# Cross-attention in two layers: the bulk loads moved from ScalarE's DMA queue to SyncE's in larger groups, and three key-stack loads merged into one

## The chip, the cores and the metric

The kernel runs on one core of one Trainium2 chip. The metric is the device time in microseconds of one execution. Three runs of the kernel before gave 325.89, 324.51 and 326.14 us, with a median of 325.89 us.

## The reference

Two cross-attention layers follow one another. Each has its own weights, and both attend to the same context. There are 16 batch items, 128 query rows, 128 context rows, width 256, 32 query heads and 8 key/value heads of size 8, all in float32:

```
q = x @ Wq + bq;  k = ctx @ Wk + bk;  v = ctx @ Wv + bv
scores = q k^T / sqrt(8) + mask          # 4 query heads share one key head
out = softmax(scores) v
z = out @ Wo + bo + x
x = (z - mean(z)) * rsqrt(var(z) + 1e-6) * gamma + beta   # the next layer's x
```

The mask that is given is all zeros; the kernel finds that out at run time and takes a branch without the mask.

## The kernel before, in words

The work is cut into 32 units: unit u is layer u // 16 and batch item u % 16. A software pipeline runs over phases t = -3, -2, ..., and every engine has a hand-written loop over t that issues its share of several units in each phase. In phase t TensorE projects unit t+3 (`project`), computes the scores of unit t (`scores`, 8 groups of 4 small matmuls), the transposed scores of an earlier unit (`scoresT`, 8 matmuls), and the products with the values and the output projection of units t-2 and t-3. The calls are interleaved by hand: one group of `scores`, one of `scoresT`, and so on through eight slots.

Float32 accuracy comes from bf16 parts. Queries and keys of a unit are each split into three bf16 parts (GpSimd from unit 2 on, VectorE for units 0 and 1), and a stack of 72 rows for each operand lets one bf16 matmul sum all nine products. The stacks are made by a way through DRAM. For each unit, SyncE's loop does the following in this order (`for t in range(-AHEAD, UNITS + 5)`, L278 on):

- `load_max_rows(t-1)` (L269): 24 KB, the negated row maxima of unit t-1 in three bf16 parts, from 96 rows of SBUF into the last three partitions of the query stack. It waits for VectorE's `max_parts`. The first `scoresT` of unit t-1 is the last slot of phase t, and it waits for this load.
- `store_y(t-4)` in the second layer (L276).
- `load_stacks(t+2)`: the query stack (L256, 72 rows of 8 KB, 576 KB), after the store of its parts has landed (L255) and its ring slot is free, then the key stack (L262) in three loads of 24 rows of 2 KB, one for each copy.
- `store_parts(t+3)`: query parts to DRAM (L241, 192 KB), and in the first layer key parts (L245, three stores of 32 KB).

The bulk inputs stand in SBUF for the whole kernel. x and the context, both transposed, come in 16 loads of 256 KB (`load_inputs`, L228): items 0 and 1 by ScalarE's queue at the start, item 2 by SyncE's, and items 3 to 15 by ScalarE's queue at the end of phases -2 to 10 (`load_later`). `load_later` also brings the bias/gamma/beta rows of each layer (384 KB, phases 0 and 8), x itself for the residual in 8 loads of 256 KB (phases 1, 3, ..., 15), the output weights of each layer (256 KB, phases 2 and 10) and the query weights of layer 1 (256 KB, phase 9).

DMAs that SyncE issues run in queue q1, those of ScalarE in q10.

Of the kernel before, what the change touches and what calls it, by code (L numbers as in the profile page):

```python
# [13 lines left out]
P = 128  # L14
# [14 lines left out]
LAG = 15  # L29
AHEAD = 3  # L30
V_AHEAD = 1
X_GROUP = 2
S_BANKS = 3
MAXT_STEPS, FLIP_STEPS, NORM_STEPS, LN_STEPS = 3, 3, 4, 4
STACK_DMAS = 1 + PARTS
LEAD = KT * D
VW = 4 * HD

# [13 lines left out]
def reads_before(u):  # L52

    return 6 * min(u, BATCH) + 4 * max(u - BATCH, 0)

def need(engine, sem, count):
# [5 lines left out]
def cross_attention(nc, x, inputs, mask, lead, w_q1, w_kv, w_o, rows, out):  # L63
    with ExitStack() as ctx:
# [3 lines left out]
        def sem(name):  # L68
            return ctx.enter_context(nc.semaphore(name))

        def sems(name, count):
            return [sem(f"{name}{n}") for n in range(count)]
# [79 lines left out]
        wq1_loaded = sem("wq1_loaded")  # L152
        wkv_loaded = sem("wkv_loaded")
        bv_loaded = sem("bv_loaded")
        rows_loaded = sems("rows_loaded", LAYERS)
        wo_loaded = sems("wo_loaded", LAYERS)
        masks_loaded = sem("masks_loaded")
        x_loaded = sems("x_loaded", BATCH // X_GROUP)
        inputs_loaded = sems("inputs_loaded", BATCH)
        stacks_loaded = sems("stacks_loaded", RING)  # L160
        q_stored = sems("q_stored", 2)
        k_stored = sems("k_stored", 2)
# [61 lines left out]
        block = ctx.enter_context(nc.Block())  # L224
        rows_d = rows.rearrange("(a n) -> a n", a=LAYERS)

        def load_inputs(engine, b):
            engine.dma_start(in_sb[:, b].rearrange("p a k l -> p (a k l)"),  # L228
                             inputs[:, b].rearrange("p a k l -> p (a k l)")).then_inc(inputs_loaded[b], 16)

        @block.sync
        def _(sp):
            sp.dma_start(lead_sb[:], lead).then_inc(lead_loaded, 16)
            sp.dma_start(wkv_sb[:].rearrange("p k a n -> p (k a n)"), w_kv).then_inc(wkv_loaded, 16)
            sp.dma_start(mask_sb[:].rearrange("p b s -> p (b s)"), mask).then_inc(masks_loaded, 16)
            load_inputs(sp, 2)

            def store_parts(u):
                two = u % 2
                sp.wait_ge(q_split[two], PARTS * (u // 2 + 1))  # L240
                sp.dma_start(q_scratch[u].rearrange("a p n -> p a n"), q_parts[:, two]).then_inc(q_stored[two], 16)  # L241
                if u < BATCH:
                    sp.wait_ge(k_split[two], PARTS * (u // 2 + 1))
                    for part in range(PARTS):
                        sp.dma_start(k_scratch[u, :, :, part].rearrange("a d (h s) -> (a d) h s", h=KV),  # L245
                                     k_parts[:, two, part]).then_inc(k_stored[two], 16)

            def load_stacks(u):
                layer, b = place(u)
                slot, two = u % RING, u % 2  # L250

                need(sp, scoresT_ready, KV * (u - RING + 1))
                if u < RING:
                    sp.wait_ge(k_padded, 1)
                sp.wait_ge(q_stored[two], 16 * (u // 2 + 1))  # L255
                sp.dma_start(q_stack[0:TERM_ROWS, slot].rearrange("p h l -> p (h l)"),  # L256
                             q_scratch[u].rearrange("a (d h) n -> (a d) (h n)", d=HD).unsqueeze(1)
                             .broadcast_to([PARTS * HD, PARTS, HEADS * L])).then_inc(stacks_loaded[slot], 16)
                if layer == 0:
                    sp.wait_ge(k_stored[two], 16 * PARTS * (u // 2 + 1))  # L260
                for of_q in range(PARTS):
                    sp.dma_start(k_stack[of_q * PARTS * HD:(of_q + 1) * PARTS * HD, slot].rearrange("p h l -> p (h l)"),  # L262
                                 k_scratch[b, layer].rearrange("d a n -> (d a) n")).then_inc(stacks_loaded[slot], 16)

            def load_max_rows(u):
                slot, two = u % RING, u % 2
                need(sp, scoresT_ready, KV * (u - RING + 1))
                sp.wait_ge(maxT_step, MAXT_STEPS * (u + 1))
                sp.dma_start(q_stack[TERM_ROWS:STACK_ROWS, slot], max_parts[:, two]).then_inc(max_rows_loaded[two], 16)  # L269

            def store_y(u):
                if u == LAST:
                    sp.wait_ge(last_step, 3)
                else:
                    sp.wait_ge(ln_step, LN_STEPS * (u + 1))
                sp.dma_start(out[u - BATCH], y[:, u % 2]).then_inc(y_left[u % 2], 16)  # L276

            for t in range(-AHEAD, UNITS + 5):  # L278
                if live(t - 1):
                    load_max_rows(t - 1)  # L280
                if BATCH <= t - 4 < UNITS:
                    store_y(t - 4)
                if live(t + 2):
                    load_stacks(t + 2)
                if live(t + AHEAD):
                    store_parts(t + AHEAD)

            for two in range(2):
                sp.wait_ge(y_left[two], 16 * BATCH // 2)
                sp.wait_ge(q_stored[two], 16 * UNITS // 2)  # L290
                sp.wait_ge(k_stored[two], 16 * PARTS * BATCH // 2)

        @block.gpsimd
        def _(pool):
# [42 lines left out]

            def add_bo(u):
                layer, b = place(u)
                if b == 0:  # L340
                    pool.wait_ge(rows_loaded[layer], 16)
                if layer == 0 and b % X_GROUP == 0:
                    pool.wait_ge(x_loaded[b // X_GROUP], 16)
                if layer == 1:
                    pool.wait_ge(ln_step, LN_STEPS * (b + 1))
                need(pool, norm_step, NORM_STEPS * ((u if u < LAST else 0) - 1) + 1)
                nc.gpsimd.tensor_tensor((last_bo if u == LAST else x_bo)[:], x_sb[:, b], rows_sb[:, layer, 0:D],  # L347
                                        ALU.add).then_inc(last_bo_ready if u == LAST else x_bo_ready, 1)
# [26 lines left out]
        def _(act):  # L375
# [53 lines left out]
                                     mask_sb[:].rearrange("p b s -> p (b s)"), ACT.Abs,  # L429
                                     accum_out=mask_sum[:, 0:1]).then_inc(sum_found, 1)  # L430

            def load_later(t):

                if t + 5 < BATCH:
                    load_inputs(act, t + 5)
                if t in (0, 8):
                    layer = t // 8
                    act.dma_start(rows_sb[:, layer],
                                  rows_d[layer:layer + 1, 0:3 * D].partition_broadcast(P)).then_inc(rows_loaded[layer], 16)
                if 0 < t < BATCH and t % X_GROUP == 1:  # L440
                    act.dma_start(x_sb[:, t - 1:t - 1 + X_GROUP],
                                  x[t - 1:t - 1 + X_GROUP].rearrange("b l d -> l b d")).then_inc(x_loaded[t // X_GROUP], 16)
                if t in (2, 10):
                    layer = t // 10
                    act.dma_start(wo_sb[:, layer].rearrange("p k n -> p (k n)"),
                                  w_o[:, layer * LEAD:(layer + 1) * LEAD]).then_inc(wo_loaded[layer], 16)
                if t == 9:
                    act.dma_start(wq1_sb[:], w_q1).then_inc(wq1_loaded, 16)

            act.wait_ge(lead_loaded, 16)  # L450
            nc.scalar.activation(bq_scaled[:], lead_sb[:, LEAD:LEAD + LAYERS * KT], ACT.Copy,
                                 scale=SCALE).then_inc(bias_scaled, 1)
# [1 line left out]
            for t in range(-AHEAD, UNITS):  # L454
                g = KV * t - LAG
                exp(g)
                exp(g + 1)
                if live(t - 1):
                    max_first(t - 1)
                if live(t - 4):  # L460
                    norm(t - 4)
                exp(g + 2)
                if live(t + AHEAD):
                    read_q(t + AHEAD, 0)
                exp(g + 3)
                if live(t + AHEAD):
                    read_q(t + AHEAD, 1)
                exp(g + 4)
                if t + AHEAD < BATCH:
                    read_k(t + AHEAD)  # L470
                if t == -AHEAD:
                    sum_mask()
                    act.wait_ge(sum_found, 1)
                exp(g + 5)
                exp(g + 6)
                exp(g + 7)
                if 0 <= t - 4 < BATCH:
                    copy_yT(t - 4)
                if -AHEAD < t:
                    load_later(t)  # L480

            exp(END_FROM)
            max_first(LAST)
# [173 lines left out]
        def _(pe):  # L657
# [42 lines left out]
            def project(u):  # L700
# [8 lines left out]
                    pe.wait_ge(qk_read, reads_before(u))  # L709
                    need(pe, v_ready, 2 * min(u - 2, BATCH))  # L710
                need(pe, yT_copied, min(u - AHEAD - 4, BATCH))
                if layer == 0:
                    pe.wait_ge(inputs_loaded[b], 16)
                w = (lead_sb if layer == 0 else wq1_sb)[:, 0:LEAD].rearrange("p (k n) -> p k n", k=KT)
                for n in range(KT):
                    for k in range(KT):
# [40 lines left out]
            def project_out(u, t):  # L757
                layer = u // BATCH
                pe.wait_ge(flip_step, FLIP_STEPS * (u + 1))
                if u % BATCH == 0:  # L760
                    pe.wait_ge(wo_loaded[layer], 16)
                if live(t - 1):
                    pe.wait_ge(maxT_step, MAXT_STEPS * t)
                elif u < LAST:
# [131 lines left out]
```

## Time and profile before

| | |
|---|---|
| median of three runs | 325.89 us |
| profiled execution | 325.89 us, its span 324.1 us |
| busy: PE, DVE, ACT, POOL | 288.1, 273.2, 209.3, 191.8 us |
| q1 (SyncE's DMAs) | 31904 packets, 36.19 MB |
| q10 (ScalarE's DMAs) | 5328 packets, 7.67 MB |

The span is the time between the first and the last recorded instruction; the rest of an execution lies around it. Times in a timeline count from the start of the span.
### The profile page before, as it was taken

To read this page: it belongs to the slowest core of one execution; us is meant where nothing else is said; L and a number is where in the kernel's file an instruction comes from. 1 tells how busy PE (TensorE), PEld (TensorE's weight loads), DVE (VectorE), ACT (ScalarE), POOL (GpSimd) and SP (SyncE) were. 2 spreads that over 40 slices of the span, in tenths; PEclk is the share of its full clock that TensorE was granted. 3 is DMA by queue.
4 is the path that set the end of the run, shared out by engine and by line. 5 is a ranking of instruction groups with operands and counts; after the bars stand their busy time and mean duration, and the time that the engine had idled before them with its cause. 6 is when DMAs were issued, how large, how long until landed. Compare 5 with 4: busy or idle time off the path is not lost.

```text
span 324.1 us, 8396 instructions
## 1 busy us (share of the span) xinstructions
PE 288.1 (89%) x2895; PEld 193.9 (60%) x2896; DVE 273.2 (84%) x630; ACT 209.3 (65%) x499; POOL 191.8 (59%) x330
## 2 busy tenths in 40 slices
PE   8358799999899799999999999999999999888870
PEld 5257666777677477766666666666556566544330
DVE  3427758999899789999999999999999999999463
ACT  3602466777577577877777777666676677655830
POOL 7123335677577776776666666666666666444533
PEclk9757789999999999999999999999999999999996
DMA  7668646666655676655454444445444444430000
GB/s 275 159 171 231 163 124 160 182 167 180 171 141 148 174 197 187 165 134 153 116 153 121 118 122 121 133 120 133 127 129 133 120 127 124 114 100 19 20 19 32
DMA packets 37275, 44.42 MB, mean 137 GB/s; under 512 B 13168, under 2 KB 29552, under 8 KB 34800
## 3 DMA queue, kind: packets, MB, share of 16 engines
q1 hardware_dynamic: 31904, 36.19, 42.1%
q10 hardware_dynamic: 5328, 7.67, 8.8%
q8 instruction: 25, 0.41, 0.6%
q14 instruction: 18, 0.15, 0.1%
HBM read 33.10 MB, written 9.96 MB: 133 GB/s over the span
## 4 chain that ended last, share of the span: by engine, by line
PE 37%; DVE 37%; DMA 11%; issue 9%; SPq 3%; POOL 1%; ACT 1%; POOLq 0%; DVEq 0%; ACTq 0%
DVE row_max L511 20%; PE misc_bank L768 8%; DMA q_stack<-max_parts 7%; PE s_bank L668 7%; PE oT_bank L751 6%; PE t_bank L691 6%; DVE o_sb L532 4%; PE qkv_bank L717 4%; DVE attnT L573 3%; DVE z L580 3%; DMA q_scratch<-q_parts 2%; PE qkv_bank L723 2%; DVE recip L538 2%; DVE max_parts L519 2%; PE qkv_bank L727 2%
## 5 line engine op out<-in xcount | busy, mean ns | idle before, releaser
L511 DVE TENSOR_REDUCE row_max<-s_bank 128x4 f32<-128x512 f32 x256 | 168.6, 678 | 24.3 <-PE s_bank L668 22.9
L386 ACT ACTIVATE probs<-t_bank 128x512 f32<-128x512 f32 x247 | 143.1, 603 | 63.5 <-PE t_bank L691 59.8
L668 PE MATMUL s_bank<-k_stack,q_stack 72*128 72x128 bf16 x1024 | 101.2, 223 | 7.6 <-DMA k_stack<-k_scratch 6.2
L668 PEld LDWEIGHTS s_bank<-k_stack,q_stack 72*128 72x128 bf16 x1024 | 75.3, 100 | 51.7 <-issue 18.6
L691 PE MATMUL t_bank<-q_stack,k_stack 75*128 75x512 bf16 x247 | 95.0, 386 | 10.1 <-ACT probs L386 5.4
L315 POOL TENSOR_TENSOR rstd<-var_eps,minus_half 128x1 f32<-128x1 f32 x31 | 17.1, 551 | 51.0 <-DVE var_eps L588 51.0
L324 POOL TENSOR_TENSOR attn<-o_sb,recip 128x256 f32<-128x256 f32 x30 | 18.8, 627 | 38.0 <-DVE recip L538 38.0
L768 PE MATMUL misc_bank<-wo_sb,attnT 128*128 128x256 f32 x124 | 34.1, 397 | 4.6 <-DVE attnT L573 3.9
L204 POOL TENSOR_TENSOR q_rest<-qT,q_parts 128x256 f32<-128x256 f32 x30 | 20.3, 676 | 28.2 <-ACT q_parts L395 28.2
L395 ACT ACTIVATE qT<-qkv_bank,bq_scaled 128x128 f32<-128x128 f32 x60 | 22.2, 371 | 21.3 <-PE qkv_bank L727 19.2
L751 PE MATMUL oT_bank<-probs,v_later 128*32 128x256 f32 x512 | 34.3, 385 | 0.3 <-issue 0.3
L751 PE MATMUL oT_bank<-probs,v_ones 128*32 128x256 f32 x512 | 34.3, 385 | 0.0
L691 PEld LDWEIGHTS t_bank<-q_stack,k_stack 75*128 75x128 bf16 x247 | 24.1, 98 | 16.1 <-ACT probs L386 9.3
L768 PEld LDWEIGHTS misc_bank<-wo_sb,attnT 128*128 128x128 f32 x124 | 21.7, 189 | 13.4 <-DVE attnT L573 10.0
L416 ACT ACTIVATE normed<-z,shift,rstd 128x256 f32<-128x256 f32 x31 | 18.6, 599 | 14.1 <-POOL shift L317 14.0
L532 DVE STREAM_TRANSPOSE o_sb<-oT_bank 128x512 f32<-128x512 f32 x32 | 22.6, 707 | 5.3 <-PE oT_bank L751 5.3
L331 POOL TENSOR_TENSOR scaled<-normed,rows_sb 128x256 f32<-128x256 f32 x31 | 22.6, 729 | 0.7 <-ACT normed L416 0.7
L347 POOL TENSOR_TENSOR x_bo<-x_sb,rows_sb 128x256 f32<-128x256 f32 x31 | 22.8, 736 | 0.0
L395 ACT ACTIVATE q_parts<-qkv_bank,bq_scaled 128x128 bf16<-128x128 f32 x60 | 22.5, 376 | 0.0
L751 PEld LDWEIGHTS oT_bank<-probs,v_later 128*32 128x32 f32 x512 | 13.4, 109 | 14.5 <-issue 8.6
L751 PEld LDWEIGHTS oT_bank<-probs,v_ones 128*32 128x32 f32 x512 | 13.3, 109 | 13.9 <-issue 8.4
L207 POOL TENSOR_TENSOR q_parts<-q_rest,q_parts 128x256 bf16<-128x256 f32 x30 | 20.1, 671 | 2.4
(93 smaller groups left out, 370.7 us busy)
## 6 DMA issues: line engine op xcount, KB each, us to landing
q_stack<-q_scratch SPq DMA_DIRECT2D x32, 576.0 KB
q_scratch<-q_parts SPq DMA_DIRECT2D x32, 192.0 KB, 5.1
k_stack<-k_scratch SPq DMA_DIRECT2D x96, 48.0 KB
in_sb<-inputs ACTq DMA_DIRECT2D x15, 256.0 KB, 5.6
x_sb<-x ACTq DMA_DIRECT2D x8, 256.0 KB, 6.4
result<-y SPq DMA_DIRECT2D x16, 128.0 KB, 1.7
k_scratch<-k_parts SPq DMA_DIRECT2D x48, 32.0 KB, 5.0
mask_sb<-mask SPq DMA_DIRECT2D x1, 1024.0 KB, 6.9
```

The source lines that it names most:

```text
L204: engine.tensor_tensor(rest, f, parts[0], ALU.subtract).then_inc(step, 1)
L207: engine.tensor_tensor(parts[2], rest, parts[1], ALU.subtract).then_inc(step, 1)
L331: nc.gpsimd.tensor_tensor(scaled[:], normed[:], rows_sb[:, layer, D:2 * D], ALU.mult).then_inc(ln_step, 1)
L347: nc.gpsimd.tensor_tensor((last_bo if u == LAST else x_bo)[:], x_sb[:, b], rows_sb[:, layer, 0:D], ALU.add).then_inc(last_bo_ready if u == ...
L386: nc.scalar.activation(probs[:, u % 2, kv], t_of(g)[:], ACT.Exp).then_inc(exp_done, 1)
L395: nc.scalar.activation(q, project_bank(u)[:, k * L:(k + 1) * L], ACT.Identity, bias=bq_scaled[:, layer * KT + k:layer * KT + k + 1], scale ...
L511: nc.vector.tensor_reduce(row_max[:, u % 2, GROUP * kv:GROUP * (kv + 1)], s_bank[(KV * u + kv) % S_BANKS][:].rearrange("p (g s) -> p g s", ...
L532: nc.vector.transpose(blocks(o_sb[:]), oT_bank[:].rearrange("p (n b l) -> p b n l", n=4, b=4)).then_inc(flip_step, 1)
L668: mm = nc.tensor.matmul(to[:, g * S:(g + 1) * S], q_stack[0:TERM_ROWS, slot, GROUP * kv + g], k_stack[0:TERM_ROWS, slot, kv], start=(g == ...
L691: mm = nc.tensor.matmul(t_of(g)[:], k_stack[0:STACK_ROWS, slot, kv], q_stack[0:STACK_ROWS, slot, GROUP * kv:GROUP * (kv + 1)], start=True, ...
L751: mm = nc.tensor.matmul(oT_bank[32 * j:32 * (j + 1), half * 2 * L:(half + 1) * 2 * L].rearrange("p (a l) -> p a l", a=2), v, probs[:, u % ...
L768: mm = nc.tensor.matmul(to, attnT[:, k], wo_sb[:, layer, k], start=(k == 0), stop=(k == KT - 1))
```

## The change

`X_GROUP` goes from 2 to 4 items of x in a load (4 loads of 512 KB). The 16 input loads become six: items 0, 1, 2-3, 4-7, 8-11 and 12-15 (256, 256, 512, 1024, 1024 and 1024 KB). `load_later` on ScalarE is gone; SyncE issues all of it at the end of its own iterations: inputs 4-7 at t = -2, 8-11 at t = 2, 12-15 at t = 6; the rows of both layers (768 KB) at t = 0; x at t = 1, 5, 9, 13; the output weights of both layers (512 KB) at t = 1; the query weights of layer 1 at t = 3. The three key-stack loads of a unit become one, whose source is the same 24 rows with a broadcast dimension of 3 ahead of them. TensorE and GpSimd wait on fewer semaphores, in fewer places.

```diff
-X_GROUP = 2
+X_GROUP = 4
+INPUT_GROUPS = ((0, 1), (1, 2), (2, 4), (4, 8), (8, 12), (12, 16))
-STACK_DMAS = 1 + PARTS
+STACK_DMAS = 2
+def input_group(b):
+    return next(n for n, (first, end) in enumerate(INPUT_GROUPS) if first <= b < end)
-        def load_inputs(engine, b):
-            engine.dma_start(in_sb[:, b].rearrange("p a k l -> p (a k l)"),
-                             inputs[:, b].rearrange("p a k l -> p (a k l)")).then_inc(inputs_loaded[b], 16)
+        def load_inputs(engine, group):
+            first, end = INPUT_GROUPS[group]
+            engine.dma_start(in_sb[:, first:end].rearrange("p b a k l -> p (b a k l)"),
+                             inputs[:, first:end].rearrange("p b a k l -> p (b a k l)")).then_inc(inputs_loaded[group], 16)
@@ load_stacks, SyncE
-                for of_q in range(PARTS):
-                    sp.dma_start(k_stack[of_q * PARTS * HD:(of_q + 1) * PARTS * HD, slot].rearrange("p h l -> p (h l)"),
-                                 k_scratch[b, layer].rearrange("d a n -> (d a) n")).then_inc(stacks_loaded[slot], 16)
+                sp.dma_start(k_stack[0:TERM_ROWS, slot].rearrange("p h l -> p (h l)"),
+                             k_scratch[b, layer].rearrange("d a n -> (d a) n").partition_broadcast(PARTS)
+                             ).then_inc(stacks_loaded[slot], 16)
@@ SyncE's loop, after store_parts(t + AHEAD)
+                if t in (-2, 2, 6):
+                    load_inputs(sp, 3 + (t + 2) // 4)
+                if t == 0:
+                    sp.dma_start(rows_sb[:], rows_d[:, 0:3 * D].partition_broadcast(P)).then_inc(rows_loaded, 16)
+                if t > 0 and t % X_GROUP == 1 and t < BATCH:
+                    sp.dma_start(x_sb[:, t - 1:t - 1 + X_GROUP],
+                                 x[t - 1:t - 1 + X_GROUP].rearrange("b l d -> l b d")).then_inc(x_loaded[t // X_GROUP], 16)
+                if t == 1:
+                    sp.dma_start(wo_sb[:].rearrange("p a k n -> p (a k n)"), w_o).then_inc(wo_loaded, 16)
+                if t == 3:
+                    sp.dma_start(wq1_sb[:], w_q1).then_inc(wq1_loaded, 16)
@@ ScalarE: the function load_later(t) and its call
-                if -AHEAD < t:
-                    load_later(t)
@@ waits: GpSimd's add_bo, TensorE's project and project_out
-                if b == 0:
-                    pool.wait_ge(rows_loaded[layer], 16)
+                if u == 0:
+                    pool.wait_ge(rows_loaded, 16)
-                if layer == 0:
-                    pe.wait_ge(inputs_loaded[b], 16)
+                if layer == 0 and b == INPUT_GROUPS[input_group(b)][0]:
+                    pe.wait_ge(inputs_loaded[input_group(b)], 16)
-                if u % BATCH == 0:
-                    pe.wait_ge(wo_loaded[layer], 16)
+                if u == 0:
+                    pe.wait_ge(wo_loaded, 16)
```

## Rows read from the trace of the kernel before

**Rows 1.** The page: TensorE's and VectorE's busy time, and the clock in 40 slices.

```profile
PE 288.1 (89%) x2895; PEld 193.9 (60%) x2896; DVE 273.2 (84%) x630; ACT 209.3 (65%) x499; POOL 191.8 (59%) x330
PEclk9757789999999999999999999999999999999996
```

**Rows 2.** Windows: engines' busy us (instructions), clock, DMA share, GB/s.

```profile
19.00:36.00 17.00, 13.58 (x100) 12.05 (x101) 11.19 (x23) 3.59 (x13) 5.71 (x11) 0.70 0.67 177
104.00:124.00 20.00, 18.00 (x192) 12.72 (x192) 17.06 (x41) 13.53 (x35) 13.37 (x24) 1.00 0.73 193
124.00:149.00 25.00, 25.00 (x273) 17.52 (x273) 23.99 (x59) 19.07 (x47) 18.07 (x31) 1.00 0.58 152
149.00:284.00 135.00, 129.55 (x1364) 83.94 (x1362) 127.75 (x289) 96.84 (x226) 85.90 (x141) 1.00 0.49 127
```

**Rows 3.** Timeline of TensorE: start, us, engine, line, operation; waits in brackets.

```profile
35.64 0.38 PE L691 MATMUL t_bank<-q_stack,k_stack 75*128 75x512 bf16 x1 [1.32 <-DMA q_stack<-max_parts]
...
47.94 0.27 PE L738 MATMUL misc_bank<-identf,row_max 128*32 128x128 f32 x1
...
111.44 0.39 PE L691 MATMUL t_bank<-q_stack,k_stack 75*128 75x512 bf16 x1 [1.91 <-DMA q_stack<-max_parts]
...
131.79 0.27 PE L738 MATMUL misc_bank<-identf,row_max 128*32 128x128 f32 x1
...
138.10 0.38 PE L691 MATMUL t_bank<-q_stack,k_stack 75*128 75x512 bf16 x1
...
140.53 0.27 PE L738 MATMUL misc_bank<-identf,row_max 128*32 128x128 f32 x1
...
284.47 0.27 PE L738 MATMUL misc_bank<-identf,row_max 128*32 128x128 f32 x1
```

**Rows 4.** Timeline of SyncE's DMA issues: the start, and one later stack load.

```profile
15.90 1.16 SPq L262 DMA_DIRECT2D k_stack<-k_scratch  x3
17.10 0.39 SPq L241 DMA_DIRECT2D q_scratch<-q_parts  x1
...
31.67 0.82 SPq L269 DMA_DIRECT2D q_stack<-max_parts  x1
...
128.46 0.85 SPq L256 DMA_DIRECT2D q_stack<-q_scratch  x1
```

**Rows 5.** Chain of waits up to the first max_parts load: start, us, what.

```profile
11.19 4.70 DMA k_scratch<-k_parts
...
17.10 3.09 DMA q_scratch<-q_parts
...
31.67 3.83 DMA q_stack<-max_parts
```

**Rows 6.** DMA view of 12 to 36 us: queue, packets, MB, share of 16 engines.

```profile
q10 hardware_dynamic: 550, 1.13, 14.1%
```

**Rows 7.** Timeline of SyncE in layer 1: one unit's stack loads and store.

```profile
196.13 0.82 SPq L256 DMA_DIRECT2D q_stack<-q_scratch  x1
197.00 1.34 SPq L262 DMA_DIRECT2D k_stack<-k_scratch  x3
198.53 0.39 SPq L241 DMA_DIRECT2D q_scratch<-q_parts  x1
```

**Rows 8.** DMA view of 180 to 280 us: issues, KB each, median us to landing.

```profile
q_scratch<-q_parts SPq DMA_DIRECT2D x12, 192.0 KB, 4.5
```

**Rows 9.** DMA view of 5.2 to 7.9 us, while the mask comes in.

```profile
DMA packets 301, 1.12 MB, mean 413 GB/s; under 512 B 144, under 2 KB 144, under 8 KB 177
```

**Rows 10.** DMA view of 188.5 to 196.6 us: one unit's whole traffic in layer 1.

```profile
q1 hardware_dynamic: 691, 0.96, 47.7%
```

**Rows 11.** DMA view of 195.6 to 196.6 us, one max_parts load alone: 40 slices in tenths.

```profile
DMA  0000000000000212221222122212222110000000
DMA packets 99, 0.02 MB, mean 25 GB/s; under 512 B 99, under 2 KB 99, under 8 KB 99
q1 hardware_dynamic: 99, 0.02, 11.3%
```

More of the change, by code:

```diff
@@ L154, in cross_attention @@
         bv_loaded = sem("bv_loaded")
-        rows_loaded = sems("rows_loaded", LAYERS)
-        wo_loaded = sems("wo_loaded", LAYERS)
+        rows_loaded = sem("rows_loaded")
+        wo_loaded = sem("wo_loaded")
         masks_loaded = sem("masks_loaded")
         x_loaded = sems("x_loaded", BATCH // X_GROUP)
-        inputs_loaded = sems("inputs_loaded", BATCH)
+        inputs_loaded = sems("inputs_loaded", len(INPUT_GROUPS))
         stacks_loaded = sems("stacks_loaded", RING)
@@ L430, in sum_mask @@
                                      accum_out=mask_sum[:, 0:1]).then_inc(sum_found, 1)
[L432 to L448, printed above, removed]
             act.wait_ge(lead_loaded, 16)
```

## The prediction

> **What bounds the kernel now.** I read the page first, then the windows, then the waits, and last the DMA view of short stretches. The page shows two engines that share the bound: TensorE is busy 288.1 us and VectorE 273.2 us of 324.1 [rows 1]. The windows show where each holds it [rows 2]. From 124 to 149 us, with no disturbance, TensorE is busy 25.00 of 25.00 us, and one phase takes 8.74 us (131.79 to 140.53 [rows 3]). In layer 1 VectorE is busy 127.75 of 135 us and a phase takes 8.47 us: 17 of them lie between the markers at 140.53 and 284.47 [rows 3]. Neither bound is touched by the change; no matmul, reduction or activation goes or comes. What can move is time in which both wait: the start (13.58 us of TensorE work in the 17 us from 19 to 36, at a mean clock of 0.70), and the phases of layer 0 that are longer than 8.74 us. Between the markers at 47.94 and 140.53 [rows 3] lie ten phases in 92.59 us, so 92.59 - 87.4 = 5.2 us are lost. The wait view puts such losses down to one small load: at 111.44 TensorE had waited 1.91 us for `max_parts`, and at 35.64 1.32 us [rows 3]. This 24 KB load is last because of what is ahead of it on the DMA engines.
>
> **The engines of a DMA.** The DMA view of 1 us around a single `max_parts` load shows 99 packets: 96 rows of 256 B and three more [rows 11]. While it moves, the share of 16 engines is 1 or 2 tenths; 3/16 is 0.19. So this load, which has 96 rows on one side and 3 partitions on the other, is done by three engines and finishes with three completion packets. One unit's whole traffic in layer 1 is 691 packets [rows 10]: 72 rows of the query stack, 72 of the key stack, 384 of the stored query parts and 96 of the maxima are 624, which leaves 67. With 3 for the maxima and 16 for the store, 48 are left for the query stack and three key loads, 12 each. Each key load (24 rows on both sides) thus runs on 12 engines, two rows on each, six rows for the three of them. The merged load has 72 partitions on one side and a broadcast of 3 as the slowest dimension on the other. Its nearest row in shape is the `max_parts` load with its 3, and I take it to run on three engines: 24 packets of 2 KB on each, where there were six.
>
> The Trainium skill has a rule for this ("DMA: Bandwidth & Descriptors", Why a DMA increments its semaphore by 16 and not by 1): the number of engines is the largest k up to 16 that divides the slowest dimension of both sides. By it, 96 against 3 gives 3 and 24 against 24 gives 12, and the trace agrees with both (99 packets; 12 each of 48). For the merged load, 3 against 72, the rule gives 3.
>
> **What a key load costs then.** The mask's 8 KB rows come at 413 GB/s, which is 25.8 GB/s on each engine [rows 9], so 2 KB take 0.079 us and 24 of them 1.9 us. In a unit's traffic the engines are 47.7% busy over 8.1 us for 0.96 MB, 64 ns for a KB [rows 10], so 2 KB take 0.129 us and 24 of them 3.1 us. Six packets take 0.5 to 0.8 us by the same rows. The addition is 1.4 to 2.3 us on three engines in each of 32 units. I take 1.5, near the mask, because the merged load has those engines to itself where the old ones ran beside each other.
>
> **The steady phases.** SyncE's queue has a loop: query stack, key stack, store of the next parts, which must land before the next query stack is issued. In layer 1 it takes 198.53 - 196.13 = 2.4 us to the issue of the store [rows 7] and 4.5 us to its landing [rows 8], 6.9 us. With 1.5 more it is 8.4, just inside the 8.47 us of a phase; layer 1 costs nothing so long as the addition stays under 1.6, and at 2.3 it would cost 0.7 us in each of 17 phases. The maxima follow in the queue: 6.9 + 1.5, then 0.4 for the key parts' stores in layer 0 (96 KB at 64 ns for a KB on 16 engines) and 0.5 for themselves (some 20 slices of 25 ns [rows 11]) is 9.3 us after the issue of the query stack. Allowed are 138.10 - 128.46 = 9.6 us [rows 3, 4]. The margin is 0.3 us.
>
> **The moved loads.** They now stand in SyncE's queue at the end of an iteration, and the next thing issued behind them is the `max_parts` load for which TensorE waits. At 413 GB/s 1 MB takes 2.5 us, 768 KB 1.9, 512 KB 1.3, 256 KB 0.6. Less the margin this gives in layer 0: inputs at t = 2 and 6, 2.2 each; x at t = 5 and 9, 1.0 each; the query weights at t = 3, 0.3; x at t = 13 stands in phases without a key store and bound by VectorE, 0. The loads at t = 1 (1 MB) stand in a phase that the low clock makes long, 10.4 us (37.5 to 47.9, the marker one phase earlier by the timeline), and count 0, with 2.2 as the other end. Sum 6.7 us, in place of the 5.2 us lost now, which I take as gone with ScalarE's queue: +1.5 us. (Issuing is not the price: SyncE has idle time ahead of each `max_parts` load. ScalarE, 65% busy, gains nothing that anyone waits for. The waits removed from TensorE and GpSimd are on loads long landed, but for the output weights in phase 3; the load at t = 2 takes that back.)
>
> **The start.** Here nothing hides. The chain is: key parts' store landed (11.19 + 4.70), key stack issued at 15.90, query parts' store at 17.10, landed at 20.19, and so on through units 1 and 2 to the `max_parts` load at 31.67, landed at 35.50 [rows 4, 5]. Each stack load stands ahead of the next store in the same queue. Added: three key loads, 3 x 1.5 = 4.5; inputs 4-7 ahead of unit 1's stack, 2.5; both layers' rows ahead of the first `max_parts` load, 1.9; together 8.9 us. Taken away: ScalarE's queue moved 1.13 MB in 12 to 36 us and held the engines 14.1% of 24 us, 3.4 us [rows 6], of which I count 2.6 (the rest is the input load beside the first key store); that store took 4.70 us beside it, and the next store took 3.09 [rows 5], so it lands 1.2 earlier (between 0 and 1.6); SyncE issues one key load in place of three, 1.16 us [rows 4], against 0.82 to 0.85 for the 72- and 96-row loads [rows 4], and counting 0.3 to 0.8 per unit it is 1.0 us in all. Together 4.8 us. The start ends 4.1 us later, bounds +1 and +8.
>
> **The sum.** Start +4.1, layer 0 +1.5, layer 1 0: +5.6 us on the profiled execution of 325.89 (span 324.1 and 1.8 around it), which is also the median of the runs. Forecast 331.5 us, its own range 328 to 336.
>
> **Rivals.** (1) The loop decides. If a packet takes nearer 0.129 us, the loop is 6.9 + 2.3 = 9.2 us, over both 8.47 and 8.74. It decides from an addition of 1.6 us on. Price: 0.7 x 17 in layer 1, 0.5 x 10 in layer 0, 3 x 0.8 at the start: 19 us more at the worst, 343 to 350. For it: 47.7% busy for 0.96 MB. Against it: that number has 12 engines on neighbouring rows.
> (2) The merged load stays on 12 engines or more, so it does not do what I read. Then the start is 4.5 lower and the margin 1.8 us: loads at t = 2 and 6 cost 0.7 each, the rest nothing. -0.4 at the start and 1.4 - 5.2 = -3.8 in layer 0: 321.7; with half of the 5.2 staying as chance lateness, 324.3. Against it: the 67 packets.
> (3) Faster, with three engines: what costs now is two queues that share each engine, packet by packet, when ScalarE sends three loads in a phase (the window 104 to 124 has DMA share 0.73 and 18.00 of 20 us of TensorE work, against 0.58 and all of it after [rows 2]). If a single queue moves the bulk at the full 413 GB/s beside the three busy engines, and inputs are early, the start gains 1 to 2 us and 5.2 us shrink to 2: 321 to 323. It decides if the slack ahead of `max_parts` is over 2.5 us at t = 2 and 6; I read 0.3.
> The Trainium skill's rule of size speaks for this side ("DMA: Bandwidth & Descriptors", Bandwidth, Measured): it says to batch DMAs to 1 MiB or more for three quarters of peak. By it the merge is a gain; this trace has 413 GB/s for a 1 MB load.
> (4) Both effects meet near nothing: the start +2, layer 0 -2. 325.9.
>
> **How the numbers follow.** Forecast 0.50, rival 1 0.14, rival 2 0.14, rival 3 0.10, rival 4 0.12. Under 0.5% (1.6 us either way, 324.3 to 327.5) a measurement of this kernel cannot tell from no change. Slower: the forecast but for its low tail 0.47, rival 1 0.14, a part of rival 4 0.04, the high part of rival 2 0.02, 0.67. Same: rival 4 0.08, forecast's tail 0.03, rival 2 0.05, 0.16. Faster: rivals 2 and 3, 0.17. The range 321.5 to 339 holds the forecast, rivals 2 and 4 and most of rival 3; it leaves out rival 1.
>
> **What would show it.** In the profile after, the completion packets of one layer-1 unit: 624 + 3 + 16 + 12 + 3 = 658 in q1, not 691. The first TensorE wait on `max_parts` ends near 40 us, not 35.6. Waits on it of some 2 us in phases 3 and 7, about 1 in 6 and 10, none in layer 1, whose phases keep 8.47 us. ScalarE issues three DMAs. Wrong would be: the key stack landing as fast as before; waits that go beyond phase 10 (rival 1); no wait on `max_parts` after phase 3 (rival 3); a longer low clock at the start, which I did not price [rows 1].

## The result, and the profile after

The changed kernel takes 337.47 us (median of four runs, 337.24 to 338.60), against 325.25 us for the kernel before in the same comparison: a ratio of 1.038, with a 95% interval of 1.034 to 1.041. That is slower by 12 us. The forecast was slower, 331.5 us, with a range of 321.5 to 339. The direction and the range held; the time that was added is twice the forecast one (12.2 us between the medians, 10.2 between the two profiled spans, 5.6 forecast). Medians here and below are over all executions, while the ratios leave out a few slow ones, among them one of 942 us in the kernel with the merge in layer 1 alone.

The page of the changed kernel: engines' busy time, and packets, MB and share of 16 engines for the two queues.

```profile
span 334.3 us, 8307 instructions
...
PE 288.1 (86%) x2896; PEld 194.0 (58%) x2896; DVE 273.6 (82%) x630; ACT 207.9 (62%) x499; POOL 191.2 (57%) x330
...
q1 hardware_dynamic: 33952, 43.27, 45.1%
...
q10 hardware_dynamic: 560, 0.59, 0.5%
```

TensorE and VectorE do the same work as before, to 0.4 us [rows 1]. All of the difference is waiting. The view of waits of the changed kernel (engine and line, waited for, us in total, times, longest) says for what:

```profile
PE t_bank L688 <- DMA q_stack<-max_parts: 13.2, 6, 5.9
...
PE s_bank L665 <- DMA k_stack<-k_scratch: 9.5, 2, 6.9
```

The same view of the kernel before:

```profile
PE s_bank L668 <- DMA k_stack<-k_scratch: 6.2, 1, 6.2
PE t_bank L691 <- DMA q_stack<-max_parts: 4.3, 3, 1.9
```

TensorE waits 12.2 us more for these two loads. Where it does so stands in its timeline of the changed kernel. The rows with `misc_bank` are the markers of a phase, those with `t_bank` the waits:

```profile
42.08 0.59 PE L688 MATMUL t_bank<-q_stack,k_stack 75*128 75x512 bf16 x1 [5.86 <-DMA q_stack<-max_parts]
...
53.85 0.27 PE L735 MATMUL misc_bank<-identf,row_max 128*32 128x128 f32 x1
...
63.71 0.39 PE L688 MATMUL t_bank<-q_stack,k_stack 75*128 75x512 bf16 x1 [3.39 <-DMA q_stack<-max_parts]
...
149.96 0.27 PE L735 MATMUL misc_bank<-identf,row_max 128*32 128x128 f32 x1
...
294.95 0.27 PE L735 MATMUL misc_bank<-identf,row_max 128*32 128x128 f32 x1
```

Against the same markers before, 47.94, 140.53 and 284.47 [rows 3], the start is 5.9 us later. The ten phases of layer 0 take 96.11 us in place of 92.59, which is 3.5 more. The 17 phases after take 144.99 in place of 143.94, 1.1 more. Together 10.5 us. A marker comes from one execution, and it moves: the kernel below with the merge in layer 1 alone runs the start and layer 0 as the kernel before does, and its profile has the first marker at 47.08 and 91.84 us for the ten phases, 0.9 and 0.8 us less. Smaller differences than that say nothing.

The one step on which the prediction stood can be counted. These are the changed kernel's queue q1 in one unit of layer 1 (199.0 to 207.2 us), and windows (engines' busy us, clock, DMA share, GB/s) in three stretches of the start:

```profile
q1 hardware_dynamic: 658, 0.96, 42.9%
```

```profile
26.50:29.50 3.00, 0.47 (x7) 0.42 (x6) 1.66 (x5) 0.00 (x0) 2.46 (x5) 0.62 0.22 68
38.00:40.00 2.00, 0.00 (x0) 0.00 (x0) 0.00 (x0) 0.00 (x0) 0.70 (x2) 0.50 0.21 75
48.20:50.20 2.00, 2.00 (x29) 1.03 (x27) 1.29 (x2) 1.81 (x6) 0.11 (x1) 1.00 0.19 67
```

658 packets, not 691 [rows 10]: exactly the 33 completions less that a load on three engines in place of three loads on 12 makes. In the three windows the DMA share is 0.19 to 0.22, about 3/16: three engines work off their 24 rows of the key stack and what is queued behind them, at 67 to 75 GB/s, and the other 13 are idle, by that share. In the first two TensorE does next to nothing.

### The profile page after: what moved, and what is told of

It reads as the page before. It is cut to its first block, busy times and chain, and to the rows that moved or that the text cites. A ratio compares the mean times of both kernels' runs of the same rounds, so it can differ in the third digit from the quotient of the medians.

```text
span 334.3 us, 8307 instructions
## 1 busy us (share of the span) xinstructions
PE 288.1 (86%) x2896; PEld 194.0 (58%) x2896; DVE 273.6 (82%) x630; ACT 207.9 (62%) x499; POOL 191.2 (57%) x330
## 4 chain that ended last, share of the span: by engine, by line
PE 39%; DVE 33%; DMA 15%; issue 8%; SPq 2%; ACT 2%; POOL 1%; POOLq 0%; ACTq 0%
DVE row_max L508 17%; DMA q_stack<-max_parts 10%; PE misc_bank L765 8%; PE s_bank L665 7%; PE oT_bank L748 7%; PE t_bank L688 6%; DMA q_scratch<-q_parts 4%; DVE o_sb L529 4%; PE qkv_bank L714 4%; DVE attnT L570 2%; DVE z L577 2%; DVE recip L535 2%; DVE max_parts L516 2%; PE qkv_bank L720 2%; PE qkv_bank L724 1%
## 5 line engine op out<-in xcount | busy, mean ns | idle before, releaser
L665 PE MATMUL s_bank<-k_stack,q_stack 72*128 72x128 bf16 x1024 | 101.1, 223 | 10.5 <-DMA k_stack<-k_scratch 9.5
```

What stands on the lines that cost most here:

```text
L665: mm = nc.tensor.matmul(to[:, g * S:(g + 1) * S], q_stack[0:TERM_ROWS, slot, GROUP * kv + g], k_stack[0:TERM_ROWS, slot, kv], start=(g == ...
```

## The experiments

All were compared with runs of the kernel before on the same chip. The median of those was 324.83 us for the first four kernels, 325.33 for the next four, 324.61 for the next two and 324.79 for the last. Ratios have 95% intervals.

**The merge alone.** The kernel before with the merged key load and nothing else.

```diff
-                for of_q in range(PARTS):
-                    sp.dma_start(k_stack[of_q * PARTS * HD:...], k_scratch[b, layer].rearrange("d a n -> (d a) n"))...
+                sp.dma_start(k_stack[0:TERM_ROWS, slot]...,
+                             k_scratch[b, layer].rearrange("d a n -> (d a) n").partition_broadcast(PARTS))...
```

> The kernel before with one part of the change: the three key-stack loads of a unit become one with a broadcast dimension of 3. All bulk loads stay on ScalarE's queue as they were. Theory A (the merged load runs on three engines, 24 rows of 2 KB each, 2.3 us in the trace of the changed kernel where six rows took 0.5 to 0.8; each of the first three units pays it in the chain of the start, and it uses up the slack ahead of max_parts in layer 0): some 331 us, between 329 and 334, the first TensorE wait on max_parts ends about 4.5 us later than before (near 40), layer 0 has more waits on max_parts than before, layer 1 keeps 8.47 us a phase. Theory B (the queue that the bulk loads stand in decides, the merged load is hidden): 325 to 327 us.

Measured: 336.00 us, ratio 1.036 (1.030 to 1.042). This one part is enough for most of the loss. Its view of waits and its markers:

```profile
PE t_bank L691 <- DMA q_stack<-max_parts: 11.7, 11, 3.1
...
PE s_bank L668 <- DMA k_stack<-k_scratch: 9.1, 2, 7.1
```

```profile
52.07 0.27 PE L738 MATMUL misc_bank<-identf,row_max 128*32 128x128 f32 x1
...
149.51 0.27 PE L738 MATMUL misc_bank<-identf,row_max 128*32 128x128 f32 x1
```

The start is 4.1 us later, and layer 0 takes 97.44 us, 4.9 more than before. Eleven waits on `max_parts` are spread over the phases, where the kernel before has three. The time is above what theory A gave (329 to 334); theory B falls.

**The moves alone.** The changed kernel with the three key loads back.

> The changed kernel with the three key-stack loads back; all bulk loads in SyncE's queue, grouped. Theory A: with the key loads on twelve engines again the slack ahead of max_parts is about 1.8 us, so only the 1 MB loads at t = 2 and 6 show, and ScalarE's traffic no longer disturbs layer 0: 322 to 326 us. Theory B (the bulk ahead of max_parts is what costs): 333 us or more, most of the changed kernel's 12 us. If the two parts simply add, this one and the kernel with the merge alone give the changed kernel's time; if they share one slack, they give less than it.

Measured: 328.91 us, ratio 1.013 (1.007 to 1.019). Both theories missed: the moves do not gain, and they are not most of the loss. The profiled execution took 332.91 us, four above this kernel's median, so its rows show places and not sizes. They show the longest wait of layer 0 behind the 1 MB load at t = 2 (SyncE and TensorE):

```profile
55.11 0.59 SPq L234 DMA_DIRECT2D in_sb<-inputs  x1
55.75 0.81 SPq L275 DMA_DIRECT2D q_stack<-max_parts  x1
...
61.38 0.61 PE L688 MATMUL t_bank<-q_stack,k_stack 75*128 75x512 bf16 x1 [3.03 <-DMA q_stack<-max_parts]
```

The `max_parts` load, issued 0.64 us after the big one, is in use 5.6 us later. Merge and moves alone give 3.6% and 1.3%, both together 3.8%: they do not add. One slack that both use up would have made the two alone sum to less than the pair, and they sum to more. A part of it can be seen: with the merge alone, where ScalarE still sends loads in every phase, layer 0 takes 97.44 us, and with both 96.11. So the moves seem to cost less on top of the merge than by themselves; why is otherwise not shown.

**The same groups on ScalarE's queue.** The moves-only kernel, with the block of bulk loads issued by ScalarE at the end of its phase.

```diff
-                if t in (-2, 2, 6):
-                    load_inputs(sp, 3 + (t + 2) // 4)          # and the rest of the block, in SyncE's loop
+                    load_inputs(act, 3 + (t + 2) // 4)         # and the rest of the block, in ScalarE's loop
```

> As the kernel with the moves only (three key loads, grouped bulk loads at the same t), but ScalarE issues the bulk loads at the end of its phase in place of SyncE. Sizes and phases are the same, the queue is not. If a bulk load costs because max_parts stands behind all of it in one queue, the two queues share the engines and max_parts is late by less: faster than the moves-only kernel by 1 to 3 us. If sharing is the worse (the loss of the kernel before in layer 0 came from it), it is slower than the moves-only kernel by 1 to 4 us. If only bytes count, within 1 us of it.

Measured: 326.64 us, ratio 1.006 (1.002 to 1.010), 2.3 us below the moves-only kernel on the same chip. The intervals of the two ratios overlap, so that a second queue softens the wait behind a large load, as the first branch said, is likely and not certain. It does not remove it: the phase behind the 1 MB load at t = 2 takes 10.60 us here.

**The bulk loads behind the maxima.** The moves-only kernel, with the block moved within SyncE's iteration.

```diff
                 if live(t - 1):
                     load_max_rows(t - 1)
+                if t in (2, 6):
+                    load_inputs(sp, 3 + (t + 2) // 4)
+                ...                                            # rows at t = 1; x, output weights, query weights as they were
                 ...                                            # store_y
                 if live(t + 2):
                     load_stacks(t + 2)
                 if live(t + AHEAD):
                     store_parts(t + AHEAD)
-                if t in (-2, 2, 6):
-                    load_inputs(sp, 3 + (t + 2) // 4)          # and the rest of the block
+                if t == -2:
+                    load_inputs(sp, 3)
```

> As the kernel with the moves only, but SyncE issues the bulk loads of t = 1 and later right after load_max_rows(t-1), ahead of the wait for the next query stack, in place of the end of its iteration; the rows go from t = 0 to t = 1. The queue is idle there for some 2 us in each phase, so a 1 MB load (2.5 us) fits but for half a microsecond. Theory A: no TensorE wait on max_parts over 0.5 us after phase 2, the phases of layer 0 near 8.74 us; 319 to 323 us, and 2 to 4 us below the moves-only kernel. If the place in the queue does not matter, the same time as the moves-only kernel.

Measured: 324.92 us, ratio 1.001 (0.997 to 1.004), 4.0 us below the moves-only kernel. The markers:

```profile
50.54 0.27 PE L737 MATMUL misc_bank<-identf,row_max 128*32 128x128 f32 x1
...
137.90 0.27 PE L737 MATMUL misc_bank<-identf,row_max 128*32 128x128 f32 x1
```

Ten phases in 87.36 us: 8.74 each, and none of the 5.2 us that layer 0 loses in the kernel before is left. But the start is 2.6 us later, which eats half of it, and layer 1 takes 145.22 us in place of 143.94, mostly in one longer phase (see the end). The expected time (319 to 323) left both out; the gap to the moves-only kernel is what was expected.

**The merge in one place at a time.** The kernel before, with the merged load for some units and three loads for the others.

```diff
+def merged(u):
+    return MERGE_FROM <= u < MERGE_TO      # 0 to 3, 3 to 16, or 16 to 32
```

> The kernel before, with the merged key-stack load for units 0 to 2 alone; units 3 to 31 keep three loads. Theory A (the three-engine load stands in the chain of the start once for each of these units): the marker of phase 3 is 4 us later, as in the kernel with the merge everywhere, and nothing after it is; 328.5 to 330 us where the kernel before has 324.8. Theory B (the start is late because of something else in that kernel, the merge costs all along): 325 to 327 us.

> The kernel before, with the merged key-stack load for units 3 to 15 alone, the rest of layer 0. Theory A (it uses up the slack ahead of max_parts, and ScalarE's loads beside it turn that into waits): phases 4 to 12 lose some 5 us more than before, most with 9.5 to 10 us a phase, start and layer 1 as before; 329 to 331 us. Theory B (hidden behind the matmuls once the pipeline runs): within 1 us of the kernel before.

> The kernel before, with the merged key-stack load for units 16 to 31 alone, layer 1. Theory A: the loop of stack load, store and landing stays just under a phase, so at most 1.3 us is lost, near the turn from layer 0 to layer 1, and the phases of layer 1 keep 8.48 us; 325 to 326 us. The rival that the loop becomes the period of layer 1 would give 0.3 to 0.7 us in each phase, 330 us or more.

Measured: units 0 to 2, 328.56 us, ratio 1.010 (1.006 to 1.014). Units 3 to 15, 330.95 us, 1.019 (1.016 to 1.023). Units 16 to 31, 324.88 us, 0.999 (0.996 to 1.002). The first two fall where theory A put them. The third is no slower, a little under its 325 to 326. In the profile of the first the marker of phase 3 is at 51.81, 3.9 us late, and no more is lost after it. In the second the start is as before, and this is its view of waits, ten waits of about 1 us each:

```profile
PE t_bank L705 <- DMA q_stack<-max_parts: 10.1, 10, 1.3
```

The phases of the second sort themselves by what ScalarE sent at the end of the phase before. These are its markers of phases 4 to 7:

```profile
57.39 0.27 PE L752 MATMUL misc_bank<-identf,row_max 128*32 128x128 f32 x1
...
67.30 0.27 PE L752 MATMUL misc_bank<-identf,row_max 128*32 128x128 f32 x1
...
76.04 0.27 PE L752 MATMUL misc_bank<-identf,row_max 128*32 128x128 f32 x1
...
86.25 0.27 PE L752 MATMUL misc_bank<-identf,row_max 128*32 128x128 f32 x1
```

Phase 4, behind 512 KB (inputs and x), takes 9.91 us; phase 5, behind 256 KB, 8.74; phase 6, behind 512 KB, 10.21. So it goes on: 8.91 and 8.74 in phases 7 and 12, behind 256 KB, and 9.5 to 10.3 in 3 and 8 to 11, behind 512 KB or more. The merged load by itself fits under a phase; it is the second 256 KB beside it that does not.

The same load with the same 24 rows on three engines thus costs 1% where it stands in a chain, 2% where bulk loads take the rest of the slack, and nothing in layer 1, where there are few. The three ratios sum to 2.8%, against 3.6% for the merge everywhere on another chip, with about 0.6% of uncertainty on either.

**Behind the maxima, and merged.** The kernel behind the maxima with the merged key load.

> The kernel with the bulk loads right behind load_max_rows(t-1), with the merged key-stack load in place of the three. No bulk stands ahead of max_parts and ScalarE's queue is empty after the start. If the merge alone used up the slack: layer 0 loses 2 to 4 us over the kernel behind the maxima with three key loads, the start 3 to 4; 330 to 333 us. If the merge only costs where bulk loads share the engines with it, the start is later by 3 to 4 us and layer 0 keeps 8.74 us a phase; 328 to 329 us.

Measured: 332.75 us, ratio 1.023 (1.019 to 1.026). From the marker of phase 3 (54.11) to that of phase 13 (144.95) are 90.84 us: layer 0 loses 3.4 us. The total is in the first branch's range, but the merge does not lose it by itself: phases 4, 5, 8 and 10 to 12 keep 8.74 us with the merged load in each. What is lost lies in phases 3, 6, 7 and 9 (1.1, 1.2, 0.8 and 0.4 us), in or next to phases in which SyncE issues a bulk load (t = 1 to 3, 5, 6 and 9). In phase 3 no wait on `max_parts` is recorded, and the granted clock is 0.50 from 54.11 to 56.00. The marker of phase 3 is 3.6 us later than behind the maxima with three key loads, as both branches said, and 6.2 later than in the kernel before. The last wait of the start is on the `max_parts` load issued at 43.61, which lands 7.9 us later: rows, x and output weights, 1.75 MB, stand ahead of it with the three-engine load.

**Eight engines.** The kernel before, with its three key loads from a buffer that has an unused row after every third.

```diff
-        k_scratch = nc.dram_tensor("k_scratch", (BATCH, LAYERS, HD, PARTS, KV * S), BF16).ap()
+        k_scratch = nc.dram_tensor("k_scratch", (BATCH, LAYERS, HD, PARTS + 1, KV * S), BF16).ap()
...
-                                 k_scratch[b, layer].rearrange("d a n -> (d a) n")...
+                                 k_scratch[b, layer, :, 0:PARTS]...
```

> The kernel before with three key-stack loads of the same 24 rows of 2 KB, but from a DRAM buffer with an unused row after every third, so that the source's slowest dimension is 8 (8 x 3 rows) in place of 24. Bytes, packets and issues are the same. If the number of engines follows the slowest dimensions of both sides, each load runs on 8 engines: a unit's queue traffic in layer 1 has 679 packets in place of 691, nine rows on an engine in place of six, which adds 3 x 0.08 to 3 x 0.13 us, 0.2 to 0.4, on a unit: 325 to 327 us against 324.8, a small part of the merge's 11 us. If it does not follow them, the count stays 691 and the time the kernel before's. If reading rows by a source of two dimensions is itself the slow thing, the time goes up by several us.

Measured: 325.23 us, ratio 1.001 (0.998 to 1.005). The DMA view of one unit, 188.4 to 196.5 us:

```profile
q1 hardware_dynamic: 679, 0.96, 45.1%
```

679, as expected for 8 engines a load: 624 + 3 + 16 + 12 + 3 x 8. Nine rows on an engine in place of six cost nothing that can be measured, though issuing the three loads takes 2.09 us in place of 1.34; twenty-four cost 11 us. The split over engines follows the slowest dimension of the access pattern, not the bytes or the rows. The rule that the prediction quoted (the Trainium skill, "DMA: Bandwidth & Descriptors", Why a DMA increments its semaphore by 16 and not by 1) says the same, and these counts for 3, 8 and 12 agree with it.

**Two versions meant to be faster.** The first takes the kernel before, ungrouped and unmerged, and from t = 1 on lets SyncE issue what `load_later` issued, right after `load_max_rows(t-1)`; up to t = 0 it stays on ScalarE.

```diff
                 if live(t - 1):
                     load_max_rows(t - 1)
+                    load_later(t)                  # the same loads in the same phases, by SyncE
-                if -AHEAD < t:
+                if -AHEAD < t < 1:
                     load_later(t)                  # ScalarE
```

> The kernel before with one thing changed: from t = 1 on, the bulk loads of load_later are issued by SyncE right after load_max_rows(t-1), in the same sizes and phases as before; up to t = 0 ScalarE issues them as before. Nothing is grouped or merged. If the place behind the maxima is what frees layer 0, its phases keep 8.74 us and the start is as before: 319 to 321 us. If grouping is what helped, it stays near the kernel before, 324 to 326 us.

Measured: 321.32 us, ratio 0.989 (0.983 to 0.995). Its markers:

```profile
47.81 0.27 PE L757 MATMUL misc_bank<-identf,row_max 128*32 128x128 f32 x1
...
135.00 0.27 PE L757 MATMUL misc_bank<-identf,row_max 128*32 128x128 f32 x1
```

The start is that of the kernel before (47.94), and the ten phases take 87.19 us in place of 92.59. The window 104 to 124 us, which had 18.00 us of TensorE work before [rows 2], is now full at nearly the same DMA share, 0.69 against 0.73:

```profile
104.00:124.00 20.00, 20.00 (x217) 14.40 (x210) 18.99 (x46) 15.79 (x40) 15.84 (x29) 1.00 0.69 187
```

The second is the grouped kernel behind the maxima with a lighter start: item 3 on ScalarE's queue and item 4 alone ahead of the chain, the rest later.

> As the kernel with the loads behind the maxima (three key loads, bulk loads right after load_max_rows), with less ahead of the start's chain: item 2 alone at the start, item 3 by ScalarE's queue as before, item 4 alone at the end of t = -2 in place of items 4 to 7, items 5 to 7 at t = 1, rows, x and output weights at t = 2, the rest one phase later. If the 1 MB load at t = -2 and the larger second load were what made the start later (2.6 us at the marker of phase 3 in the kernel behind the maxima), the start is at or below the kernel before and layer 0 keeps 8.74 us a phase: 318 to 321 us. If the start is late for another reason, 323 to 325 us.

Measured: 322.24 us, ratio 0.993 (0.989 to 0.997), a little above its 318 to 321; its profiled execution has a span of 318.2 us, the marker of phase 3 at 47.35 and that of 13 at 134.53. It cannot be told from the first, so grouping is worth nothing that shows here. That the place is what counts is shown within SyncE's queue by the kernels before and behind the maxima, 4.0 us apart; the first version changes queue and moment together, and ScalarE issuing the same loads at that moment was not tried.

## Why the prediction was right or wrong, point by point

**The bound and the place of the loss: held.** No engine's work changed, and the difference is waits on the key stack and on `max_parts`, in the start and in layer 0, with a stretch of low clock behind one of them.

**Three engines: held,** and shown by the count of 658, the DMA share of 0.2, and the kernel with eight. Rival 2 falls.

**The price of the merged load: held where it can be read alone.** In layer 1 of the changed kernel SyncE's timeline has the query stack at 198.07 and the store at 200.47:

```profile
198.07 0.81 SPq L262 DMA_DIRECT2D q_stack<-q_scratch  x1
...
200.47 0.36 SPq L247 DMA_DIRECT2D q_scratch<-q_parts  x1
```

The DMA view of 180 to 280 us gives the store's landing:

```profile
q_scratch<-q_parts SPq DMA_DIRECT2D x12, 192.0 KB, 5.8
```

The loop is 2.4 + 5.8 = 8.2 us, where 8.4 was forecast and 6.9 was before. The addition is 1.3 us, where 1.5 was taken. (Of the 2.4 us some 0.8 are SyncE's wait for GpSimd's query parts, so 8.2 is an upper bound of the loop.) The loop stays under the phase of 8.5, and layer 1 keeps its period, as said. Rival 1, which needed an addition over 1.6, falls.

**The start: mis-sized, +4.1 forecast and +5.9 measured.** The chain of waits of the changed kernel (start, us, what) against [rows 5]:

```profile
11.93 1.88 DMA k_scratch<-k_parts
...
14.62 5.90 DMA q_scratch<-q_parts
...
22.26 7.33 DMA q_scratch<-q_parts
...
34.37 7.58 DMA q_stack<-max_parts
```

The first wait on `max_parts` ends at 42.08, where the prediction had it near 40. Three gross terms, 8.9 us, stood against credits of 4.8. If the gross ones were right, 3.0 of the 4.8 came; which of them did can be read in part.

The credit for an earlier store came, and not for the reason given. The first key store lands at 13.81, where it was 15.89, and the query store behind it is issued 2.5 us early. In the kernel with the loads behind the maxima and three key loads it then lands at 19.28, 0.9 us earlier than the 20.19 of before (1.2 was counted; other profiles with the start of before have 20.0 to 20.8):

```profile
14.95 4.33 DMA q_scratch<-q_parts
```

In the changed kernel it lands at 20.52: the merged load ahead of it takes back 1.2. But the kernel with the merge alone keeps ScalarE's load beside the first key store, and there it lands just as early, at 13.71 (11.17 + 2.54). So that load is not what held it; what did stays open.

The credit of 2.6 us for ScalarE's traffic is the one that is not to be found. Behind the maxima, inputs 4 to 7 alone stand ahead of the chain up to the marker of phase 2: by the sum's terms 2.5 - 2.6 - 1.2, or 1.3 us earlier. The marker is at 39.42 in place of 37.51, 1.9 later. For the merge alone, which keeps ScalarE's traffic, the terms are 4.5 - 1.0 = 3.5, and 4.1 and 3.9 were measured (merge everywhere, units 0 to 2). The gross prices were near. That the credits fall so short where queues are full is argued from these sums, and not shown by itself.

**Layer 0: mis-sized, +1.5 forecast and +3.5 measured.** The lost time is 8.7 us in ten phases; the forecast said 6.7. By phase (3, 4, 6, 7, 10) it said 2.2, 0.3, 1.0, 2.2 and 1.0, and 4.4, 0.6, 1.1, 1.1 and 1.5 came. The waits on `max_parts` in these phases are 3.39, none, 0.95, 0.95 and 1.35, in all 6.6 us, as much as the forecast had; that the sum met is partly luck, for the two 1 MB loads, priced alike, cost very different waits. SyncE's issues of the two, and of the `max_parts` load behind each:

```profile
55.49 0.59 SPq L234 DMA_DIRECT2D in_sb<-inputs  x1
56.84 0.77 SPq L275 DMA_DIRECT2D q_stack<-max_parts  x1
...
95.32 0.59 SPq L234 DMA_DIRECT2D in_sb<-inputs  x1
...
97.92 0.79 SPq L275 DMA_DIRECT2D q_stack<-max_parts  x1
```

The second had 2.6 us before the maxima came, the first 1.35: its `max_parts` load lands 6.83 us after its issue. The term that the sum left out is the clock. Windows of the phase behind the first one, from its marker on:

```profile
53.85:60.32 6.47, 6.47 (x67) 4.92 (x65) 6.18 (x14) 4.83 (x13) 3.46 (x6) 1.00 0.87 272
60.32:63.71 3.39, 0.00 (x1) 0.00 (x1) 1.45 (x3) 0.00 (x0) 1.01 (x3) 1.00 0.77 206
63.71:68.50 4.79, 4.79 (x37) 2.92 (x38) 2.66 (x6) 2.38 (x6) 0.82 (x2) 0.64 0.50 147
68.50:76.28 7.78, 7.78 (x88) 5.39 (x87) 6.64 (x18) 5.38 (x14) 5.86 (x10) 1.00 0.24 74
```

TensorE stands for 3.4 us, and after it the granted clock, which had been full (2.4 GHz), is 0.64 on average for 4.8 us; from 65.50 to 66.96 it is 0.50, the lower level of 1.2 GHz. Phases 3 and 4 lose 4.9 us together, of which the wait is 3.4. The other 1.5 or so fall in this stretch, and no other wait is recorded for them. The profile of the moves alone has the same at the same place: a wait of 3.03 us, and then 0.50 from 61.40 to 65.47. (The busy time of the whole execution is unchanged all the same: phase 2, at the start, is at 9.68 us in place of 10.43.) The prediction named a longer low clock at the start as what it had not priced; it came one phase behind the start.

**Layer 1: +1.1 where 0 was forecast.** It goes in phases 13 and 14, around x at t = 13: that load was counted at 0, and the trace has a wait of 0.73 us on `max_parts` at 165.52.

**Moving the loads off ScalarE's queue: taken as gone, and gone, but the place was not questioned.** The sum struck out the 5.2 us that layer 0 loses before. In the changed kernel phases 5, 8, 9, 11 and 12 do keep 8.74 us; the loss stands in the phases behind SyncE's own bulk loads, as forecast, and is larger than what went. It goes altogether when the bulk stands behind `max_parts`, in either size, which the prediction did not consider: it took the end of the iteration as the only place. Rivals 3 and 4 needed a layer 0 that loses 2 and 3.2 us and a start no more than 2 late. It loses 8.7, and both fall.

## What to carry to other kernels

Before merging DMAs with a broadcast, look at the slowest dimension of both sides: a broadcast of 3 in front of 24 rows puts the whole load on three engines. In a queue that a small, late, awaited load must use, put bulk transfers right behind that load rather than ahead of it; here this was worth 1%. Price an extra transfer by the slack at its place, together with what else uses it: the same one cost 1%, 2% and nothing in three places, and at most 0.2 us in the phases of layer 0 that it shared with only 256 KB of bulk. When a wait of TensorE grows to some microseconds, look at the granted clock behind it too: here 3.4 us of waiting were followed by 1.5 us lost to slower matmuls.

## What the runs showed that was not expected

Issuing the merged load takes 0.72 us and the three loads 1.34, and the 0.6 us saved in each unit never showed. The first projection's eight matmuls take 1.1 to 1.9 us from profile to profile at full clock, and the first query store is issued between 8.84 and 10.07 us, with and without grouped loads; no wait is recorded for it, and its cause stays open. In five of the profiles one phase near the end of layer 1 is 9.6 us long, in different phases and with no DMA wait; it moves the profiled time by 1.1 us and was not followed up.
